# Cross-attention kernel: token scores, query weight slots, token column, table load and audio weights reordered

### Which function is being tuned?

```python
def _cross_attention(q_in, kv_in, wq, bq, wk, bk, wv, bv, wo, bo, bias_k, bias_v):
    qh = (q_in @ wq + bq).reshape(b, q_len, H, K)      # H 16, K 128
    kh = (kv_in @ wk + bk).reshape(b, t, H, K)
    vh = (kv_in @ wv + bv).reshape(b, t, H, K)
    kh = jnp.concatenate([kh, jnp.broadcast_to(bias_k, (b, 1, H, K))], axis=1)
    vh = jnp.concatenate([vh, jnp.broadcast_to(bias_v, (b, 1, H, K))], axis=1)
    weights = softmax(jnp.einsum('bqhk,bthk->bhqt', qh, kh) / scale)
    ctx = jnp.einsum('bhqt,bthk->bqhk', weights, vh).reshape(b, q_len, H * K)
    return ctx @ wo + bo
...
x = x + _cross_attention(_layer_norm(x), ctx, ctx, ...)   # twice, with their own weights
x = x + gelu(_layer_norm(x) @ w_fc1 + b_fc1) @ w_fc2 + b_fc2
out = x + tanh(gate) * audio_attention(x, _layer_norm(ctx))   # 16 heads of 16
```

### What does the change do?

The wq chunks' slots of the ring are freed by the query products (`q_mm`) and no longer by the key products (`qp_mm`). The token scores of the last two heads are issued before `through_keys` of the last but one head, and ScalarE and VectorE take them one head earlier. The turn of the high and of the low probabilities are separate functions, and the last tile's low turn stands behind the turn of an average; the way out of the token column stands one tile earlier than its way in. Head 0 of the output projection is issued before the transpose of the token column. A load of the Sqrt table stands at the start of `output_projection` on ScalarE. In the second block, the preparation of the audio weights is spread over more heads.

```diff
@@ the ring of weights
-                chunks.append(((wq, wk)[n % 2][l][n // 2], (qp_mm, DC * (H * l + HPC * (n // 2 + 1)))))
+                chunks.append(((wq, wk)[n % 2][l][n // 2], ((q_mm, H * l + HPC * (n // 2 + 1)),
+                                                               (qp_mm, DC * (H * l + HPC * (n // 2 + 1))))[n % 2]))
@@ SyncE
-            def turn_probs(t):
+            def turn_high(t):
                 i = t % 2
                 sp.wait_ge(ph_hi, t + 1)
                 if t >= 2:
                     sp.wait_ge(pv_done, t - 1)
                 sp.dma_start_transpose(pT[:, i, 0:NT, :], ph[:, i, 0:TC]).then_inc(pth_full[i], 16)
+
+            def turn_low(t):
+                i = t % 2
                 sp.wait_ge(ph_lo, t + 1)
                 sp.dma_start_transpose(pT[:, i, NT:2 * NT, :], ph[:, i, TC:2 * TC]).then_inc(ptl_full[i], 16)
...
-            def token_probs(l):
+            def token_probs_out(l):
                 sp.wait_ge(tok_moved, l + 1)
                 sp.dma_start(scratch.rearrange("(t p) -> t p", t=TILES), tokT).then_inc(tok_out, 16)
+
+            def token_probs_in(l):
                 sp.wait_ge(tok_out, 16 * (l + 1))
...
                     if 1 <= x <= TILES:
-                        turn_probs(t0 + x - 1)
+                        turn_high(t0 + x - 1)
+                    if 1 <= x < TILES:
+                        turn_low(t0 + x - 1)
+                    if x == TILES + LAG - 1:
+                        token_probs_out(l)
                     if x == TILES + LAG:
-                        token_probs(l)
+                        token_probs_in(l)
                     if x > LAG:
                         turn_average(t0 + x - LAG - 1)
+                    if x == TILES:
+                        turn_low(t0 + x - 1)
@@ TensorE, query_projection
-                    if h % 2 == 1:
+                    if h % 2 == 1 and h < H - 1:
                         token_score(h - 1)
                         token_score(h)
...
                     if h == H - 2:
                         pe.wait_ge(q_lo, H * (l + 1))
+                        token_score(h)
+                        token_score(h + 1)
                     through_keys(h)
@@ TensorE, attention
                     if x == TILES + LAG - 1:
+                        head(l, 0)
                         pe.wait_ge(ptok_done, TILES * (l + 1))
                         nc.tensor.transpose(TB[0][0:TILES, 0:P], ptokc[:, :], ident[:, :]).then_inc(tok_turned, 1)
                         keep_clock(4)
-                        for h in range(HEADS_IN_TAIL):
+                        for h in range(1, HEADS_IN_TAIL):
                             head(l, h)
@@ ScalarE, query_projection
-                    if h == H:
+                    if h == H - 1:
                         act.wait_ge(tok_scores, l + 1)
@@ ScalarE, output_projection
+                table(ACT.Sqrt)
                 act.wait_ge(tok_in, 48 * (l + 1))
                 nc.scalar.activation(ptok16, ptok, ACT.Copy, scale=TOK_SCALE).then_inc(ptok_hi, 1)
...
-                    if l == 1 and h == 4:
-                        for c in range(DC):
+                    if l == 1 and h in (4, 5):
+                        c = h - 4
...
@@ VectorE, output_projection
-                    if l == 1 and h == 3:
+                    if l == 1 and h == 4:
                         dve.wait_ge(sd_ready, 1)
...
-                    if l == 1 and h == 2:
+                    if l == 1 and h in (2, 3):
...
-                    if l == 1 and h == 5:
+                    if l == 1 and h in (5, 6):
...
```

More of the change, by code:

```diff
@@ L1335, in output_projection @@
                             .then_inc(sd_ready, 1)
-                    if l == 1 and h == 4:
-                        for c in range(DC):
-                            act.wait_ge(kv_centred, c + 1)
-                            nc.scalar.activation(wkv[:, 0, c, :], kvg[:, c, :], ACT.Copy, scale=W_SCALE).then_inc(kv_hi, 1)
+                    if l == 1 and h in (4, 5):
+                        c = h - 4
+                        act.wait_ge(kv_centred, c + 1)
+                        nc.scalar.activation(wkv[:, 0, c, :], kvg[:, c, :], ACT.Copy, scale=W_SCALE).then_inc(kv_hi, 1)
                     if l == 1 and h == H - 1:
@@ L1496, in output_projection @@
                         ins.then_inc(wv2_ready, 1)
-                    if l == 1 and h == 2:
+                    if l == 1 and h in (2, 3):
+                        c = h - 2
                         dve.wait_ge(kv_mean, 1)
-                        for c in range(DC):
-                            nc.vector.tensor_tensor(kvg[:, c, :], kvg[:, c, :], TB[0], ALU.subtract).then_inc(kv_centred, 1)
-                    if l == 1 and h == 5:
[L1502 to L1505, removed]
+                        nc.vector.tensor_tensor(kvg[:, c, :], kvg[:, c, :], TB[0], ALU.subtract).then_inc(kv_centred, 1)
+                    if l == 1 and h in (5, 6):
+                        c = h - 5
+                        dve.wait_ge(kv_hi, c + 1)
+                        nc.vector.scalar_tensor_tensor(wkv[:, 1, c, :], kvg[:, c, :], W_SCALE, wkv[:, 0, c, :],
+                                                       ALU.mult, ALU.subtract).then_inc(kv_lo, 1)
                     if h + 6 < 4 * WCH + 4:
```

### What did one profiled run look like?

The page is one execution under the profiler, slowest core; times in us unless marked ns, Lnnn a source line. Parts: engine busy times, 40 slices in busy tenths (PEclk is TensorE's granted clock), DMA queues, the critical chain, the costliest instruction groups (busy, mean ns, idle before and its releaser), DMA issues.

```text
span 1481.2 us, 24729 instructions
## 1 busy us (share of the span) xinstructions
PE 1419.8 (96%) x9188; PEld 891.6 (60%) x9188; DVE 983.6 (66%) x2034; ACT 867.0 (59%) x1564; POOL 469.7 (32%) x379
## 2 busy tenths in 40 slices
PE   8899999999999999999999999999899899999987
PEld 5466666666666654466666666666554455555555
DVE  6665555555556657676566566665557888888886
ACT  5655445544555446545544555445445698888987
POOL 3534425334334200144433433430002333333300
PEclk9999999999999999999999999999999999999999
DMA  5299899898899730398889889988721699999998
GB/s 198 64 228 191 163 185 183 161 187 180 173 177 179 157 102 29 88 205 187 177 171 181 184 164 180 187 164 155 172 58 37 133 218 218 213 210 220 219 201 167
DMA packets 672083, 246.95 MB, mean 167 GB/s; under 512 B 644716, under 2 KB 646236, under 8 KB 671964
## 3 DMA queue, kind: packets, MB, share of 16 engines
q1 hardware_dynamic: 671964, 245.38, 81.6%
HBM read 85.28 MB, written 0.52 MB: 58 GB/s over the span
## 4 chain that ended last, share of the span: by engine, by line
PE 73%; DVE 8%; DMA 7%; ACT 5%; SPq 3%; issue 2%; ACTq 0%; DVEq 0%
PE SC L755 40%; PE PV L755 33%; DMA core<-qc 4%; DVE qc L1538 2%; ACT qc L1278 2%; DVE prob L1520 1%; DMA qc<-core 1%; DVE core L1579 1%; DMA core<-core 1%; ACT prob L1269 1%; SPq L550 1%; ACT core L1262 1%; DVE core L1571 1%; DVE core L1419 1%; DMA core<-in_wv_dram 1%
## 5 line engine op out<-in xcount | busy, mean ns | idle before, releaser
L755 PE MATMUL PV<-core 128*128 128x256 f16 (+1 forms) x4800 | 542.1, 271 | 16.6 <-DMA core<-qc 7.4
L755 PEld LDWEIGHTS PV<-core 128*128 128x128 f16 x4800 | 458.7, 98 | 88.7 <-issue 15.1
L1211 ACT ACTIVATE prob<-SC,core 128x500 f32<-128x500 f32 x336 | 223.8, 674 | 419.5 <-DVE core L1544 419.5
L755 PE MATMUL SC<-ctxT,qc 128*128 128x500 f16 x2016 | 445.4, 375 | 0.0
L1513 DVE TENSOR_REDUCE mx<-SC 128x1 f32<-128x500 f32 x336 | 224.9, 670 | 331.9 <-PE SC L755 331.9
L755 PEld LDWEIGHTS SC<-ctxT,qc 128*128 128x128 f16 x2016 | 196.2, 97 | 208.2 <-issue 1.9
L683 POOL CAST ctxT<-stage 128x750 f16<-128x750 f32 x64 | 69.3, 1083 | 454.9 <-PE SC L755 239.3
L1571 DVE SCALAR_TENSOR_TENSOR core<-prob,core 128x1500 f16<-128x1500 f32 x112 | 194.4, 1736 | 4.3 <-ACT core L1220 4.3
L1220 ACT ACTIVATE core<-prob 128x1500 f16<-128x1500 f32 x112 | 162.7, 1453 | 3.6
L755 PE MATMUL SC<-ctxT 128*128 128x512 f16 x576 | 137.1, 381 | 8.4 <-DVE core L1579 8.3
L755 PE MATMUL SC<-qc 128*128 128x512 f16 x480 | 113.5, 381 | 11.7 <-DVE mx L1520 11.7
(11 more groups left out here) (135 smaller groups left out, 1321.5 us busy)
## 6 DMA issues: line engine op xcount, KB each, us to landing
stage<-in_ctx_nat_dram SPq DMA_DIRECT2D x64, 384.0 KB, 3.9
stage<-in_ctx_t_dram SPq DMA_DIRECT2D x64, 375.0 KB, 3.4
stage<-in_ctx_p_dram SPq DMA_DIRECT2D x32, 384.0 KB, 3.9
core<-in_wq_dram SPq DMA_DIRECT2D x8, 512.0 KB, 3.7
core<-in_wk_dram SPq DMA_DIRECT2D x8, 512.0 KB, 3.6
core<-in_wv_dram SPq DMA_DIRECT2D x8, 512.0 KB, 5.1
core<-in_wo_dram SPq DMA_DIRECT2D x8, 512.0 KB, 5.2
core<-core SPq DMA_TRANSPOSE x224, 4.1
```

Of the source, the lines that this page charges most:

```text
L755: return nc.tensor.matmul(o, a, c, start=start, stop=stop, skip_group_check=skip)
L1211: nc.scalar.activation(prob[:, i, c * CW:c * CW + w], SETS[i][c][:, 0:w], ACT.Exp, bias=nmax[:, i, :], accum_out=sum3[:, i, c:c + 1]).then ...
```

### What were the times without the change?

| | us |
|---|---|
| median of 3 runs | 1482.26 |
| lowest, highest | 1479.71, 1484.2 |
| the profiled execution | 1483.11 |
| its span | 1481.2 |
| TensorE matmuls busy | 1419.8 (96%) |
| VectorE busy | 983.6 (66%) |
| ScalarE busy | 867.0 (59%) |
| GpSimd busy | 469.7 (32%) |

### What did the forecast say?

TensorE, busy 96% of the span, was taken to bound the kernel. Query slots -4.3, token scores -4.7, head 0 -1.4 and block ends +4.4 sum to -6.0 us: 1476.3 us, range 1471.0 to 1481.5.

### Faster or slower?

New time over old: 0.994, so faster.

The changed kernel takes 1473.38 us (median of 6 runs, 1471.62 to 1476.71) against 1481.82 us (6 runs): ratio 0.994, 95% interval 0.9923 to 0.9957. That is 8.4 us less by the medians; 1476.3 us was predicted, with a range of 1471.0 to 1481.5. The two profiled executions differ by 7.9 us (1475.24 against 1483.11 us), their spans by 8.0 us.

A forecast was written before the change was run, and what follows sets the result against it.

The forecast's parts named there:

- Query weight slots: Query projection, both blocks: freeing each slot by its own reader removes TensorE's waits for low parts, 4.3 us off.
- Token scores: First score tile of both blocks: scores issued earlier remove waits of 2.4 and 2.3 us for the token row, 4.7 us off.
- waits for turns that come closer: Behind the earlier token scores: half of their gain lost to transposes that meet loads, 2.4 us, in the slower case.
- Idle time filled by head 0: End of each block: head 0 ahead of the column's transpose fills 0.72 us idle, 1.4 us off in two blocks.
- Late turn of the last tile's low probabilities: End of each block: this transpose stands behind an average VectorE finishes later; some 0.7 us of the 2.2 us charged.
- The strongest way to slower: Block ends: late transpose delays last weighted sum and weight loads, 4 us more a block; about 1486.7 us; chance of slower 0.05.
- Table load: End of each block, straight ahead of the token column: 1.28 us and a 0.2 us activation, within the 2.2 us charged.
- The end of a block as a whole: End of each block: 2.2 us charged for late transpose and table load, against 0.72 us of idle time filled.
- Audio weights: Second block's audio weight preparation, spread over more heads: runs where TensorE does not wait, 0 us.

### Why was the prediction right, and which of its terms were not?

The kernel became 8.4 us faster (1481.82 to 1473.38 us, ratio 0.994, interval 0.9923 to 0.9957); 6.0 us were predicted. The main cause is that TensorE, which is busy 96% of the time, lost its waits at the start of both attention blocks: two of 0.9 us in each block for a query head's low part, and one of 2.4 and 2.3 us for the row of token scores. Putting back the later token scores alone made the changed kernel 5.8 us slower (1479.17 us), putting back the slots' release by the key products alone made it 3.2 us slower (1476.58 us; 4.3 us by the ratios). Against these stands one new loss: without the table load ahead of the token column the kernel took 1469.63 us, 3.75 us less.

- **Query weight slots, predicted 4.3 us: right.** ScalarE no longer holds the split of the next query weights until the key products of four heads are done. Undoing it brought two waits of 0.9 us back in each block, and 2.14 and 2.13 us a block when the timelines are lined up. I had counted three waits. The first (0.37 and 0.31 us) isn't of this cause and stayed; gaps too small to be listed, some 0.3 us a block, went instead.
- **Token scores, predicted 4.7 us: right in the mechanism, too small.** The second score tile came 2.50 and 2.49 us earlier, which are the waits of 2.4 and 2.3 us. What the sum left out is the clock: in the second block of the kernel before, the wait was followed by a stretch with a granted clock of 0.57, where a tile of scores took 5.64 us in place of 3.96 us; that went too (1.7 us). A second such stretch a few tiles on, behind a wait of 2.30 us for a turn (a transposing DMA of the probabilities), also went, and the wait fell to 1.14 us. That second one is not surely the change's doing: the same wait was 0.87 to 2.82 us in the kernels that kept the early scores. With the later scores put back, both waits (2.42 and 2.36 us) were followed by a slow tile. The prediction also named a loss of up to 2.4 us to waits for turns that come closer. Some of it is there: 0.5 us was given back in the first block, and the wait ahead of the second block's first weighted sum grew from 0.49 to 1.59 us.
- **Idle time filled by head 0, predicted 1.4 us (0.72 us in each block): about that in sum, but not where it was expected.** The whole old end of the block took 1471.44 us, the new order without the table load 1469.63 us, 1.8 us less, though the intervals overlap. In the traces nothing of it is in the first block (55.34 and 55.27 us from the last but one weighted sum to the layer norm), because the wait for the token column grows by 0.6 us there, and 1.5 us is in the second (62.85 and 61.38 us from the last matmul of the last score tile to the layer norm), where a wait for late value weights shrinks. That the sum comes out near 1.4 us is luck in part. The shares of head 0, the earlier way out of the column and the late turn were not measured apart.
- **Late turn of the last tile's low probabilities, predicted as a cost of some 0.7 us in each block: right in sign, too large by the traces.** With the turn early again the waits for the token column and the value weights fell by about 0.3 us a block. The time fell by 1.5 us by the ratios, an amount that the intervals don't separate from nothing. The strongest way to slower that I named, the late turn holding up the last weighted sum by some 4 us a block, was seen at 0.41 us in the first block and not in the second.
- **Table load, predicted as 1.5 us a block: near in sum, wrong in how it comes about.** The prediction took the 1.48 us of the load and its activation as what TensorE loses. Taking the load out gave 3.75 us by the medians, against 3.0 us predicted. In the first block the wait for the column fell from 2.73 to 1.45 us (with the load it was 2.15 to 2.73 us in four kernels), and a stretch at half clock behind it went, another 1.4 us. In the second block the wait fell from 2.15 to 0.79 us and the slow stretch went too (1.35 us), but a wait of 1.33 us for late value weights came back, so the block gained 1.2 us. The slow stretch, which the prediction left out, is 1.4 us in each block, and the returning wait takes as much back in the second. The load is not an extra one: the kernel before has it too, at 546.89 us ahead of the layer norm and at 1064.55 us among the heads of the output projection, where TensorE doesn't wait for it. The change moves it to where TensorE does; taken out, it ran behind the column again (541.82 and 1051.72 us).
- **The end of a block as a whole, predicted as 1.5 us lost in each block (2.2 us charged, 0.7 us filled): not so in either, and near in sum by luck.** Lined up, the first block lost 3.5 us (a wait of 2.73 us for 0.73 us, the late turn, and the half clock). The second gained 0.1 us, since the kernel before had a wait of 2.09 us for late value weights a few heads on, and the time that TensorE now waited at the column it no longer waited there. I had read only the first block's end. In sum that is 3.4 us, where 3.0 us were predicted; by the medians, with the whole end put back, it is 1.9 us.
- **Audio weights, predicted 0: nothing else shows.** With them as before, the stretch from token column to layer norm takes 41.13 us, as in the changed kernel.

The parts add up to most of it: 3.2 and 5.8 us for the two moves at the start of a block, 1.8 us for the new order at its end, less 3.75 us for the table load, is 7.05 us of the 8.4 us. The rest is within what the medians move from one set of executions to the next (the changed kernel's own executions span 5.1 us). The profiled executions also differ by 0.92 us up to TensorE's first wait for a query head, ahead of what the change alters there, and by 1.8 us the other way behind the last changed instruction, which no part of the change is known to explain: over the eight kernels that last stretch takes 381.0 to 385.2 us.

The Trainium skill, page "ScalarE: Activation LUTs", section "What ACT_TABLE_LOAD costs", gives about 1283 ns for the load and about 1380 ns for a drain, 2.66 us for every switch. The trace agrees on the first (1.28 us) and shows no drain: the activation ahead ended at 506.60 us, the load started at 506.62 us, and the next useful activation ran at 508.02 us, so the switch cost 1.42 us of ScalarE's time here. The measurement decides: 1.42 us is the figure to use for this kernel.

### What carries over to other kernels?

Give each ring slot the semaphore of its own reader; a shared, later one shows up as a wait of TensorE in a place that seems to belong to another engine. Before a preparatory instruction such as a table load is put "in a wait", look whether the engine's next instruction is the one that TensorE waits for: here it belonged behind the token column, not ahead of it. And price a wait of TensorE like these, of 2.1 to 2.8 us, with the half-clock stretch that may follow it, 1.4 to 1.7 us each in these profiles, and take off a wait further on that it would merely replace.

### What did the runs show of the hardware?

A wait of about the same length is followed by a stretch at half clock in one execution and not in the next. The wait for the token column was 2.73 us in the changed kernel and was followed by it; it was 2.48 us with the audio weights as before, and the clock stayed at 1.00. The wait for the token row was 2.42 us in the first block both before the change and with the scores put back; in the first the next tile took 3.96 us, in the second 5.64 us. In the second block the wait for the column was 2.15 us in both the changed kernel and the one with the slots as before; the first then ran a stretch at half clock and took 41.13 us from the column to the layer norm, the second did not and took 39.78 us. The two levels of the clock are 2.4 and 1.2 GHz. From TensorE's table by stretch of the kernel with the audio weights as before, and of the kernel before, and TensorE's timeline of the kernel with the slots as before:

```profile
508.00:512.00 4.00, 3.64 (x19) 1.85 (x20) 2.61 (x5) 2.30 (x4) 0.00 (x0) 1.00 0.83 263
```

```profile
71.00:75.00 4.00, 3.82 (x19) 1.79 (x20) 2.19 (x4) 2.67 (x7) 0.00 (x0) 1.00 0.21 44
```

```profile
1051.26 0.35 PE L768 MATMUL SC<-small,core 128*128 128x448 f16 x1 [2.15 <-DVE small L1495]
...
1091.04 1.77 PE L768 MATMUL SC<-xT,dmean 128*128 128x448 f32 x4 [0.23 <-DVE xT L1665]
```

So a profile of one execution can carry a few microseconds, in either direction, that the median doesn't have.
